# A graph network's ELU stage: TensorE's work in blocks of two pairs of groups

### Which function is being tuned?

```python
h   = relu(layernorm(x))
e   = concat([h[src], edge_attr], axis=1) @ w1.T + b1      # 200000 x 128
e   = elu(batchnorm(e, bn1_w, bn1_b))                      # the stage that the change touches
s   = segment_sum(e, dst, 6250)                            # and this sum, in the same stage
agg = s / maximum(count(dst), 1)[:, None]
y   = concat([h, agg], axis=1) @ w2.T + b2
out = x + elu(batchnorm(y, bn2_w, bn2_b))
```

### What does the change do?

TensorE goes through the pairs by twos. A block does the transposes of pairs q and q + 1, the turned sums of q - 3 and q - 2, and then the segment sums of q - 1 and q, so that its tiling changes twice in two pairs; before, it changed twice in each. The sums of two pairs go to two halves of one PSUM bank, and ScalarE copies both with one instruction (the first pair and the last alone). VectorE loads the columns of a block's four groups with one load in place of four. The odd pair at the end joins a block.

```diff
@@ -395,6 +395,15 @@
                 turn(it, U)
             turn(TURNS, SHORT)

+        def pairs_in(groups):
+
+            return PU if groups == U else SHORT // 2 + 1
+
+        def pair_form(it, q):
+
+            tail = isinstance(it, int) and it == TURNS and q == SHORT // 2
+            return (1, TAIL_ROWS) if tail else (2, P)
+
         def scale_tiles(eng, it, tiles, scale):

             eng.wait_ge(ln_ready, it + 1)
...
@@ -887,10 +896,10 @@
                 m = it * PU + q
                 pe.wait_ge(elu_ready, m + 1)
                 pe.wait_ge(hot_ready, m + 1)
-                wait(pe, rows_copied, m)
+                wait(pe, rows_copied, m if q % 2 else m - 1)
                 for k in range(K):
                     for g in range(groups):
-                        last = pe.matmul(ps[g * HALF:(g + 1) * HALF, 4, 0:C], one_hot[0:rows, q % NPS, g, k, :],
+                        last = pe.matmul(ps[g * HALF:(g + 1) * HALF, 4, q % 2 * C:(q % 2 + 1) * C], one_hot[0:rows, q % NPS, g, k, :],
                                          m_buf[0:rows, q % NPS * 2 + g, k * C:(k + 1) * C],
                                          start=(k == 0), stop=(k == K - 1), tile_position=(0, g * HALF))
                 last.then_inc(win_ready, 1)
...
@@ -903,25 +912,24 @@
                 pe.transpose(ps[:, 6 + q % 2, 0:used], win_rows[0:used, q % 2, :], ident[0:used, 0:used]).then_inc(win_turned, 1)

             def turn_c(it, groups):
-                for q in range(groups // 2):
-                    turn_lines(it, q, 2, P)
-                    before, slot = norm(it, q - 2, PU)
-                    if exists(before):
-                        windows(before, slot, 2, P)
-                    before, slot = norm(it, q - 3, PU)
-                    if exists(before):
-                        turn_windows(before, slot, 2)
+                for q in range(0, pairs_in(groups), 2):
+                    turn_lines(it, q, *pair_form(it, q))
+                    turn_lines(it, q + 1, *pair_form(it, q + 1))
+                    for ago in (3, 2):
+                        before, slot = norm(it, q - ago, PU)
+                        if exists(before):
+                            turn_windows(before, slot, 2)
+                    for ago in (1, 0):
+                        before, slot = norm(it, q - ago, PU)
+                        if exists(before):
+                            windows(before, slot, 2, P)

             pe.wait_ge(flag_ready, 1)
             wide = pe.value_load(flag[0:1, 0:1], min_val=0, max_val=N)
             with pe.If(wide < WIN):
                 edge_turns(pe, turn_c)
-                turn_lines(TURNS, SHORT // 2, 1, TAIL_ROWS)
-                windows(TURNS, SHORT // 2 - 2, 2, P)
-                turn_windows(TURNS, SHORT // 2 - 3, 2)
-                windows(TURNS, SHORT // 2 - 1, 2, P)
+                windows(TURNS, SHORT // 2, 1, TAIL_ROWS)
                 turn_windows(TURNS, SHORT // 2 - 2, 2)
-                windows(TURNS, SHORT // 2, 1, TAIL_ROWS)
                 turn_windows(TURNS, SHORT // 2 - 1, 2)
                 turn_windows(TURNS, SHORT // 2, 1)
             with pe.Else():
...
@@ -1073,29 +1081,34 @@
                 act.activation(m_buf[0:rows, f:f + groups, :], ps[0:rows, b:b + groups, :], ACT.Exp,
                                bias=minus_one[0:rows, 0:1]).then_inc(exp_ready, 1)

-            def copy_rows(it, q, groups):
-                m = it * PU + q
+            def copy_rows(it, first, pairs, groups):
+
+                m = it * PU + first
                 used = groups * HALF
-                act.wait_ge(win_ready, m + 1)
-                wait(act, win_turned, m - 2 + 1)
-                act.activation(win_rows[0:used, q % 2, :], ps[0:used, 4, 0:C], ACT.Copy).then_inc(rows_copied, 1)
+                slot = first % 2
+                act.wait_ge(win_ready, m + pairs)
+                wait(act, win_turned, m)
+                rows = slice(slot * C, (slot + 1) * C) if pairs == 1 else slice(0, 2 * C)
+                act.activation(win_rows[0:used, :, :].rearrange("p b c -> p (b c)")[:, rows],
+                               ps[0:used, 4, rows], ACT.Copy).then_inc(rows_copied, pairs)

             def turn_c(it, groups):
-                for q in range(groups // 2):
-                    exponent(it, q, 2, P)
-                    before, slot = norm(it, q - 2, PU)
-                    if exists(before):
-                        copy_rows(before, slot, 2)
+                for q in range(0, pairs_in(groups), 2):
+                    if isinstance(it, int) and it == 0 and q <= 2:
+                        if q == 2:
+                            copy_rows(0, 0, 1, 2)
+                    else:
+                        copy_rows(it, q - 3, 2, 2)
+                    exponent(it, q, *pair_form(it, q))
+                    exponent(it, q + 1, *pair_form(it, q + 1))

             act.wait_ge(flag_ready, 1)
             wide = act.value_load(flag[0:1, 0:1], min_val=0, max_val=N)
             act.wait_ge(bn1_ready, 1)
             with act.If(wide < WIN):
                 edge_turns(act, turn_c)
-                exponent(TURNS, SHORT // 2, 1, TAIL_ROWS)
-                copy_rows(TURNS, SHORT // 2 - 2, 2)
-                copy_rows(TURNS, SHORT // 2 - 1, 2)
-                copy_rows(TURNS, SHORT // 2, 1)
+                copy_rows(TURNS, SHORT // 2 - 2, 2, 2)
+                copy_rows(TURNS, SHORT // 2, 1, 1)
             with act.Else():
                 def slow_group(n, rows):
                     act.wait_ge(slow_in, 16 * (n + 1))
...
@@ -1321,12 +1334,18 @@
                 hot(one_hot[0:rows, q % NPS, 0:groups, :, 0:WIN].rearrange("p g k w -> p (g k) w"),
                     count(it, 2 * q), groups, rows, iota_row).then_inc(hot_ready, 1)

-            def add_window(it, q, g):
+            def load_bases(it, q, groups):
+
+                _, bases = nc.values_load_multi_w_load_instructions(
+                    base_row[0:1, ds(count(it, 2 * q), groups)], engines=(mybir.EngineType.DVE,), min_val=0, max_val=N - 1,
+                    skip_runtime_bounds_check_because="each base is the smallest node number of a group")
+                return [bases[2 * p:2 * p + 2] for p in range(-(-groups // 2))]
+
+            def add_window(it, q, g, bases):
                 n = count(it, 2 * q + g)
-                base = dve.value_load(base_row[0:1, ds(n, 1)], min_val=0, max_val=N - 1)
                 dve.wait_ge(win_turned, it * PU + q + 1)
                 wait(dve, win_added, n)
-                table = agg[:, 0, ds(base, WIN)]
+                table = agg[:, 0, ds(bases[g], WIN)]
                 dve.tensor_tensor(table, table, ps[:, 6 + q % 2, g * HALF:g * HALF + WIN], ALU.add).then_inc(win_added, 1)

             def invert_counts():
...
@@ -1338,21 +1357,28 @@
                 dve.wait_ge(cnt_step, 2)
                 dve.scalar_tensor_tensor(out=inv_part, in0=cnt_part, scalar=1.0, in1=inv_part, op0=ALU.min, op1=ALU.mult).then_inc(cnt_step, 1)

-            LAG_C = 3
             def turn_c(it, groups):
-                for q in range(groups // 2):
-                    elu(it, q, 2, P)
-                    if isinstance(it, int) and it == 0 and q == 2:
-                        invert_counts()
-                    before, slot = norm(it, q - LAG_C, PU)
-                    if exists(before):
-                        add_window(before, slot, 0)
-                    if isinstance(it, int) and it == TURNS and q == SHORT // 2 - 1:
-                        sum_hot(TURNS, SHORT // 2, 1, TAIL_ROWS)
-                    else:
-                        sum_hot(*norm(it, q + 1, PU), 2, P)
-                    if exists(before):
-                        add_window(before, slot, 1)
+                pairs = pairs_in(groups)
+                for first in range(0, pairs, 2):
+                    start = isinstance(it, int) and it == 0 and first <= 2
+                    bases = None
+                    if not start:
+                        bases = load_bases(it, first - 3, 4)
+                    elif first == 2:
+                        bases = [None] + load_bases(it, 0, 2)
+                    for q in (first, first + 1):
+                        elu(it, q, *pair_form(it, q))
+                        if isinstance(it, int) and it == 0 and q == 2:
+                            invert_counts()
+                        before, slot = norm(it, q - 3, PU)
+                        added = exists(before)
+                        if added:
+                            add_window(before, slot, 0, bases[q - first])
+                        after, next_q = norm(it, q + 1, PU)
+                        if not (isinstance(it, int) and it == TURNS and q + 1 == pairs):
+                            sum_hot(after, next_q, *pair_form(after, next_q))
+                        if added:
+                            add_window(before, slot, 1, bases[q - first])

             dve.wait_ge(sums_cleared, 4)
```

(13 more changed lines are left out.)

### What does the profiler show before the change?

The page is one execution under the profiler, slowest core; times in us unless marked ns, Lnnn a source line. Parts: engine busy times, 40 slices in busy tenths (PEclk is TensorE's granted clock), DMA queues, the critical chain, the costliest instruction groups (busy, mean ns, idle before and its releaser), DMA issues.

```text
span 2349.1 us, 53601 instructions
## 1 busy us (share of the span) xinstructions
PE 2098.3 (89%) x13765; PEld 1539.6 (66%) x13765; DVE 1846.8 (79%) x4165; ACT 1474.6 (63%) x2412; POOL 1625.0 (69%) x1673
## 2 busy tenths in 40 slices
PE   5689999989899989999899899899995799999996
PEld 5456666666666666666666666666663688888873
DVE  6577788778788778887778787778886688888886
ACT  5366666667676666776667666666662355555554
POOL 5777777777777777777777777777777455555543
PEclk9799999999999999999999999999997899999997
DMA  7555555555555555555555555555554777777741
GB/s 203 172 162 169 170 179 178 178 161 188 163 180 171 176 180 165 184 179 175 172 169 189 168 166 180 179 170 180 179 172 151 248 243 247 249 243 254 238 154 55
DMA packets 176504, 430.98 MB, mean 183 GB/s; under 512 B 36298, under 2 KB 64330, under 8 KB 176279
## 3 DMA queue, kind: packets, MB, share of 16 engines
q1 hardware_dynamic: 130648, 335.39, 41.8%
q0 software_dynamic: 45344, 92.86, 14.9%
q10 hardware_dynamic: 288, 0.26, 0.0%
HBM read 318.71 MB, written 109.66 MB: 182 GB/s over the span
## 4 chain that ended last, share of the span: by engine, by line
PE 45%; POOL 35%; issue 13%; ACT 2%; DVE 2%; DMA 1%; DVEq 0%; POOLq 0%; ACTq 0%; SPq 0%
POOL edge_buf L666 34%; PE ps L845 8%; PE ps L882 8%; PE ps L846 8%; PE ps L893 7%; PE ps L816 6%; PE ps L831 3%; PE ps L805 2%; PE ps L903 2%; POOL edge_buf L699 2%; DMA edge_buf<-p_table,src_idx 1%; PE ps L854 1%; ACT ps L1033 1%; PE ps L957 1%; DVE match_bf L1217 1%
## 5 line engine op out<-in xcount | busy, mean ns | idle before, releaser
L666 POOL DMA_INDIRECT edge_buf<-p_table,src_idx x1417 | 1354.4, 956 | 441.9 <-issue 428.6
L1024 ACT ACTIVATE edge_buf<-ps,vecs 128x512 f32<-128x512 f32 x391 | 267.9, 685 | 421.9 <-PE ps L816 414.9
L1217 DVE TENSOR_SCALAR match_bf<-agg,node_id 128x512 bf16<-128x512 int16 x1078 | 368.9, 361 | 127.7 <-ACT ps L1033 67.7
L816 PE MATMUL ps<-edge_buf,wT 128*128 128x512 f32 x716 | 409.6, 655 | 0.0
L845 PE MATMUL ps<-node_hot_a,p_high 128*128 128x512 f32 x693 | 304.3, 439 | 106.0 <-ACT edge_buf L1024 106.0
L699 POOL TENSOR_SCALAR edge_buf<-edge_buf,bn_k 128x1024 f32<-128x1024 f32 x196 | 234.2, 1195 | 214.6 <-PE ps L882 200.4
L831 PEld LDWEIGHTS ps<-ident,edge_buf 128*128 128x128 f32 x1417 | 178.7, 144 | 277.7 <-issue 164.9
L1073 ACT ACTIVATE edge_buf<-ps,minus_one 128x1024 f32<-128x1024 f32 x196 | 218.0, 1112 | 199.5 <-PE ps L882 199.5
L1015 ACT ACTIVATE edge_buf<-ps 128x512 f32<-128x512 f32 x391 | 232.7, 595 | 128.4 <-PE ps L805 124.9
L1203 DVE TENSOR_TENSOR edge_buf<-edge_buf,ps 128x512 f32<-128x512 f32 x358 | 242.6, 678 | 70.4 <-PE ps L831 47.0
L1044 ACT ACTIVATE node_hot_a<-match_bf 128x512 fp32r<-128x512 bf16 x462 | 274.0, 625 | 29.9 <-DVE match_bf L1217 25.4
(11 more groups left out here) (124 smaller groups left out, 3331.5 us busy)
## 6 DMA issues: line engine op xcount, KB each, us to landing
edge_buf<-in_edge_attr SPq DMA_DIRECT2D x130, 768.0 KB
z_edges<-edge_buf SPq DMA_DIRECT2D x130, 768.0 KB
edge_buf<-z_edges SPq DMA_DIRECT2D x130, 768.0 KB, 4.2
win_rows<-p_table SPq DMA_DIRECT2D x1920, 0.5 KB
edge_buf<-p_table,src_idx POOLq DMA_INDIRECT x1417
w_all<-in_src SPq DMA_DIRECT2D x33, 256.0 KB
p_table<-x_sb SPq DMA_DIRECT2D x7, 448.0 KB, 2.8
agg<-inverse_counts SPq DMA_DIRECT2D x31, 101.0 KB, 4.9
```

Of the source, the lines that this page charges most:

```text
L666: pool.indirect_dma_start(out=g_buf[0:rows, r % U, k * C:(k + 1) * C], out_offset=None, in_=p_dram[:, :], in_offset=bass.IndirectOffsetOnA ...
L816: pe.matmul(z_bank[:, 0:edges], wT[:, 1, :], t_buf[:, n % NPS, 0:edges], start=True, stop=True).then_inc(q_ready, 1)
L1024: act.activation(z_buf[:, n % EB, 0:edges], bank[:, 0:edges], ACT.Identity, bias=vecs[:, 5:6]).then_inc(saved, 1)
L1217: dve.tensor_scalar(match_bf[:, i % 2, :], src_16, node_id[:, a:a + 1], None, ALU.is_equal).then_inc(node_matched, 1)
```

### What were the times without the change?

| what | value |
|---|---|
| median of the runs | 2352.5 us |
| the profiled execution, time | 2350.93 us |
| its span | 2349.1 us |
| PE busy in the span | 2098.3 us (89%) |
| DVE busy | 1846.8 us (79%) |
| ACT busy | 1474.6 us (63%) |
| POOL busy | 1625.0 us (69%) |
| 2000 to 2100 us (ELU stage): PE, PEld, DVE, ACT, POOL busy | 98.33, 81.04, 85.28, 58.16, 52.73 us |
| 2000 to 2100 us: granted clock, DMA share | 1.00, 0.78 |

### What was predicted before the run?

The prediction took a closed loop through the ELU, 4.64 us for two pairs against 4.55 before, as the bound. 8 us for blocks and 6 for turns' ends gave 2352.5 + 14, about 2367 us, range 2355 to 2379.

### Faster or slower?

Change in run time: +0.5%.

The changed kernel takes 2365.71 us, the median of five runs (2363.0 to 2366.41), beside 2353.68 us before in five runs: a ratio of 1.005, with a 95% interval of 1.0037 to 1.0063. It is slower by 12 us; 2367 us had been forecast. In the two profiled executions the ELU stage, from GpSimd's first scaled pair to its first instruction of the node stage, takes 2292.5 - 1831.8 = 460.8 us before and 2306.7 - 1835.6 = 471.1 us after. The stage before it shares its code, and started the ELU stage anywhere from 1829.0 to 1835.6 us in the eight kernels profiled for this study; that part of a difference between two traces isn't the change's.

The account below looks back on a forecast made before the run.

Parts of the forecast that it names:

- neither engine waited for another before: ELU stage before the change: TensorE and VectorE run without waiting for another engine and tie, at 2.27 us a pair.
- loop work hidden at the turn's end: ELU stage before the change: the turn's end hid 6 x (2.27 - 2.19) = 0.5 us of loop work.
- the change takes work off TensorE: ELU stage: TensorE's own work for two pairs falls to 4.04 us, where the stage had needed 4.55.
- The ring's length: ELU stage, closed loop through a block's own ELU: 3.62 us without the sums plus 1.02 for them, 4.64 us for two pairs.
- The extra at the turn's end: ELU stage, end of each turn: 0.2 us of formerly hidden loop work now lies on the closed loop, 6 us more.
- three of four register loads' stalls go: VectorE ahead of the table additions: three of four register loads' stalls vanish, out of 38.3 us idle in 300.
- The fast alternative: ELU stage: other work covers the wait for the ELU, TensorE's 4.04 us sets the pace, about 2321 us; chance of faster 0.16.
- 8 us for the blocks: ELU stage loop body: 31 turns of three blocks, each longer by 0.09 us, 93 x 0.09 = 8 us lost.

### Why was the prediction right?

**The main cause.** The change gained nothing, and the kernel takes 12 us longer (2365.71 us, ratio 1.005), because the new order closes a ring. The segment sums of a block's first pair follow the transposes of the same pair, so TensorE, ScalarE and VectorE wait for each other in turn: transposes, exponential, ELU, sums, the next transposes. The ring takes 4.58 us for two pairs; before, two pairs took 4.55 us (13.65 / 3). That it binds was shown by shortening one instruction in it. With VectorE's register load (the four column numbers for a block's table additions) moved from ahead of the block's first ELU to behind it, the kernel took 2354.87 us, and the blocks in the middle of a turn stayed at 4.58 us; with, on top, half of each block's first exponential left out (0.69 us in place of 1.11), it took 2323.37 us, though ScalarE was busy only 54 us of 100.

**The 12 us have two parts.** A turn of three blocks grew by 0.31 us, from 13.65 to 13.96. With the load of four columns moved behind the ELU it was 13.82: 0.17 of the 0.31 us remained with the ring alone, and the other 0.14 went with the load. Put alone into the kernel before, loads by fours made the turn 13.80 us, 0.15 longer. There, in the changed kernel, and in the changed kernel with half of each block's first exponential left out, the two pairs at a turn's head take 4.80 us: that block's length is VectorE's order with the load in it. So the load costs almost as much over the old time as the ring does; the ring is why the work taken off TensorE brought nothing.

**That neither engine waited for another before was not quite so.** The forecast began with TensorE and VectorE tied, both without a wait. VectorE did wait for nobody. But the transposes of a pair started 0.14 to 0.22 us after the end of the ELU that frees their banks, in each of 120 pairs counted from 1900 to 2180 us, and once a turn they waited 0.40 us for it:

```profile
2049.13 1.22 DVE L1315 SCALAR_TENSOR_TENSOR edge_buf<-edge_buf,ps 128x1024 f32<-128x1024 f32 x1 [0.29 <-issue]
...
2050.47 0.85 PEld L882 LDWEIGHTS ps<-ident,edge_buf 128*128 128x128 f32 x8 [0.40 <-POOL edge_buf L699]
2050.49 1.06 PE L882 MATMUL ps<-ident,edge_buf 128*128 128x128 f32 x8 [0.23 <-POOL edge_buf L699]
```

The row names GpSimd, but by the program GpSimd scales two pairs ahead, and its instruction for this pair ended at 2046.03; the ELU ended at 2050.35. So most of the 0.5 us a turn that the forecast took for loop work hidden at the turn's end was TensorE waiting for VectorE, whose own order, loads included, set the pace there before the change as well.

**That the change takes work off TensorE was right, and it came to nothing.** In 300 us the idle time at changes of tiling fell from 44.5 to 21.8 us, and a wait of 43.1 us for the ELU took its place. The Trainium skill, in "TensorEngine Tiling (Array Packing)", section "Key Properties", says that switching the tiling mode drains TensorE. The trace agrees, with 0.17 us of idle weight loading ahead of the first instruction after each change.

**The ring's length was right within 0.06 us.** It was put together from the start of the stage, where the engines wait for one another without the sums (3.62 us), and 1.02 us for the sums: 4.64 us, measured 4.58. The sums start 0.06 us after the ELU's end where the transposes at the start had taken 0.15.

**The extra at the turn's end was right in size and was put down to the wrong thing.** 0.2 us a turn was guessed for unnamed loop work; the block at the turn's head is 0.22 us longer than the others, 31 x 0.22 = 7 us. Of it 0.16 us lies between the exponential and the ELU, where VectorE's load of four columns stands, and with that load moved behind the ELU alone the excess fell to 0.08 us and the kernel to 1.0021 times the time before, from 1.005.

**That three of four register loads' stalls go was wrong.** On the kernel before, loading four columns at once in place of one at a time gave a ratio of 1.0008 (0.9999 to 1.0018). Idle time rose from 0.68 to 0.86 us per two pairs, since the load lost the long instruction that half of the single loads had hidden behind. In the changed kernel this load made the turn's head longer, and it left two limits a tenth of a microsecond apart in the middle of a turn, 4.58 us (the ring) and 4.47 (VectorE's order with the load in it). That is why leaving out half of the exponential gave 0.4% alone, and 1.3% once the load was out of the way.

**The fast alternative was priced too low.** If the wait for the ELU were covered, TensorE's own 4.04 us (its weight loads for two pairs and two changes of tiling) were to set the pace, for 2321 us. With the sums taken out of the ring (each block sums the two pairs of the block before) and more slots for the exponentials, the block took 4.43 us and the kernel 2342.24 us; with those slots alone it took 2362.28. The transposes of a block's second pair still wait for the ELU of the block before, since the transposes have two pairs of PSUM banks and a block fills both. Under the first ring lay a second; the forecast took one wait away and went straight to TensorE's busy time.

**That the total came within 2 us is partly luck.** The forecast was 8 us for the blocks and 6 for the turns' ends, 14 in all. The blocks gave a third of their part, 93 x (4.58 - 4.55) = 2.8 us: the ring's length was off by only 0.06 us, but it exceeds the old period by only 0.03. The turns' heads gave 31 x 0.22 = 6.8 us, near a guess. That makes 9.6 us in the loop; the other 2.4 of the 12 us lie in the stage's start and end or in scatter, where the forecast put nothing.

What stays open: in the run with the sums out of the ring, the ELU started 0.49 us behind the last addition, load of four included, where the others needed 0.73 to 0.77 and 1.06 at a turn's head. Its loads begin at other places of the row; whether that is the reason wasn't tried. So how the 20 us that this run gained divide between the ring and a cheaper load isn't shown. Nor was the second ring tested by a run with more slots for the one-hot matrices.

### What carries over to other kernels?

Before work is put closer to what it depends on, add up the ring that it closes, instruction by instruction and with the hand-over times, from a place in the trace where the engines do wait for each other (a stage's start is one), and compare it with the period, not with busy time. A saving on two engines that are both busy 85 to 98% is worth nothing if the new order makes a ring as long as the old period. A register load costs what it can't hide behind: put it after a long instruction, and look at the idle time that it leaves before joining several into one. When a forecast is a small difference of two long times, as 4.64 and 4.55 us here, its sign can be sound while its size is not.

### What did the runs show of the hardware?

A VectorE load of four column numbers from SBUF into registers left 0.73 to 0.77 us of idle time behind a 0.20 us addition (1.06 to 1.09 at a turn's head, where the loop's own work may add to it), and 0.16 to 0.24 us behind a 1.22 us ELU, in two blocks of three. A load of one left 0.20 to 0.38 us behind a 0.55 us comparison, and none behind a 1.22 us ELU: fewer loads aren't less waiting. A copy of 128x256 from PSUM by ScalarE took 0.38 us, two of 128x128 took 0.28 each, so that part of the change did save what it was to save, on an engine whose copies aren't in the ring.
